# Half of the adjacency built ahead of the two weighted passes, and bias rows in wide products

## The chip, the cores and the metric

The kernel runs on one core of a Trainium2 chip. The metric is the device time of one launch in microseconds (us), the median of three runs. Names of engines: PE is TensorE (its weight loads, PEld, stand apart in the profile), DVE is VectorE, ACT is ScalarE, POOL is GpSimd, SP is SyncE.

## The reference

Four graph layers over 6250 nodes with 128 features and 106,250 edges sorted by destination. Each layer starts with `h = relu(layernorm(x))` and adds its output to `x`:

```
L0  Wij = ssp(f_ij @ W_f1 + b_f1) @ W_f2 + b_f2          # filter, one row per edge
    agg = segment_sum((h @ W_in)[idx_j] * Wij * cutoff, idx_i)
    x  += ssp(agg @ W_o1 + b_o1) @ W_o2 + b_o2
L1  z = h @ W;  e = leaky(z[src] @ a_src + z[dst] @ a_dst)   # attention
    x += segment_sum(softmax over dst of e * z[src], dst)
L2  x += relu(((segment_sum((h * deg_out^-1/2)[src], dst)) * deg_in^-1/2) @ W + b)
L3  two convolutions with edge weights ew, the same edges in both:
    out = segment_sum((z @ W)[src] * dinv[src] * ew * dinv[dst], dst) + b, then prelu
```

The last layer's three feature maps are equal, so they are computed once.

## The kernel before, in words

Edges stand in 104 chunks of 1024 (`CHUNKS`), each of 8 tiles of 128 edges (`TILES`). Nodes stand in 49 blocks of 128 (`BLOCKS`). The program is a filter stage (L0), an attention stage (L1) and three passes: pass 2 (L2, counts) and the weighted passes 3 and 4 (the two convolutions of L3), with short node stages between them. Each engine runs its own instruction list in order; semaphores tie them together. The order within a list is that in which the stages are handed to `walk` (L380): for each turn n it calls every stage function for chunk n minus that stage's lag. In the filter stage the turns run in a hardware loop of four chunks; in the attention stage they are written out.

*Filter stage.* Per chunk SP loads source and destination rows (`load_edges` L563). PE computes the first filter layer into psA (`filter_one` L1053), ACT takes abs, exp and ln of it (`filter_ssp` L856), DVE adds the parts (`filter_sum` L1446), PE computes the second layer into psB, with a product of `ones16` and `bf2_rows` for the bias ahead of each tile's product (`filter_two` L1073). PE spreads the window's node rows over the edges (`window_rows` L1061), ACT scales them into the row buffer G (`keep_rows` L865), DVE multiplies both (`messages` L1505), PE adds up edges with one source within a tile (`low_sources_summed` L1083, `high_sources_summed` L1093), ACT copies the sums to G (`sums_kept` L887). POOL scatters the 8 tiles with an accumulating indirect DMA into four sum tables (`scatter` L726, L737); each scatter waits for the one four before it. G has four buffers, so `keep_rows` waits for the scatters of the chunk four before.

*Attention stage.* POOL gathers 8 tiles of rows per chunk (L694). In each turn PE runs `per_edge` of the last chunk (L1158), a row product (L1163), `masked_scores` of this one (L1148), `sums_turned` of the chunk before the last (L1178 to L1180) and `weighted_rows` (L1170). DVE runs `new_maxima` (its last short step, L1620, releases `per_edge`), `window_onehot` (L1362), `exponents` (from L1632), `weights`, `merge` (L1670 waits for `sums_turned`) and `largest` (L1593).

*Passes.* Of each chunk's 8 tiles some are thin: POOL gathers their source rows (L712), DVE makes a weighted one-hot (L1748), PE multiplies both (L1211). The others are dense: DVE makes two one-hots (L1736 over the low 7 bits of the source, L1737 over 600 keys of block and slot), PE multiplies them (L1200), ACT copies the result into an adjacency plane (L970), and PE multiplies the whole table of 49 blocks with the planes of four chunks together (`dense_sums`, L1225), a quarter in each of the four turns after them. DVE adds the sums of each dense tile into `acc` (L1770). Pass 3 has 2 dense tiles of 8, both built in it and stored to DRAM by SP; pass 4 has 3, two of them loaded back by SP and one built.

The rest of the program by line numbers:

Of the kernel before, what the change touches and what calls it, by code (L numbers as in the profile page):

```python
# [24 lines left out]
F32 = mybir.dt.float32  # L25
# [6 lines left out]
P = 128  # L32
# [12 lines left out]
TURN = 2 * GROUP  # L45

# [32 lines left out]
class Mix:  # L79
# [3 lines left out]
    def __init__(self, n, dense, loaded, stored, counts, chunks, before):  # L83
# [3 lines left out]
        self.rows0 = before.rows0 + before.thin if before else 0  # L87
        self.made0 = before.made0 + before.built * chunks if before else 0
# [11 lines left out]
    def rows(self, use):  # L100
        return use * (16 * self.thin) + 16 * (self.rows0 * (self.chunks // ROWS))

    def indices(self, use):
        return use * 16 + 16 * (self.index * (self.chunks // ROWS))
# [9 lines left out]
def build_program(nc, a, out):  # L114
# [23 lines left out]
    STORED = 2  # L138
    mixes = {}
    for n, what in ((2, (3, 0, False, True)), (3, (2, 0, True, False)), (4, (3, STORED, False, False))):  # L140
        mixes[n] = Mix(n, *what, CHUNKS, mixes.get(n - 1))
# [6 lines left out]
    adjacency = nc.dram_tensor("adjacency", [GROUPS, P, STORED * PLANE], F32, kind="Internal").ap()  # L148
    sums_dram = [nc.dram_tensor(f"sums_{q}", [ACC, TW], F32, kind="Internal").ap() for q in range(SUMS)]

    with ExitStack() as ctx:
# [26 lines left out]
        srch = sb("srch", E_COLS, BF16)  # L178
        srcl = sb("srcl", E_COLS, BF16)
# [6 lines left out]
        assert 3 * PLANE <= behind  # L186
        dloc = [sb(f"dloc{k}", TILES) for k in range(2)]
# [54 lines left out]
        srclo = srcf  # L242
# [19 lines left out]
        zeros = rest[:, 0:ZERO]  # L262
        h7 = big[0][:, 0:BW]
# [17 lines left out]
        ex_ps = psB[:, 512 + 2 * P:512 + 2 * P + TILES]  # L281

# [44 lines left out]
        midx = [sem(f"mixed_idx{r}") for r in range(ROWS)]  # L327
        mrows = [sem(f"mixed_rows{r}") for r in range(ROWS)]
        mixed = sems("mixed", "made counted kept applied spread")
        adj_moved = [sem(f"adj_moved{g}") for g in range(2)]  # L330
# [49 lines left out]
        def walk(eng, general, over, near, every_chunk, every_step, lags, credit=False,  # L380
                 steps=BLOCKS):
# [7 lines left out]
            with eng.Else():  # L389
# [4 lines left out]
                if steps > 1:  # L394
# [117 lines left out]
        def adjacency_of(group):  # L512

            return adjacency[group] if isinstance(group, int) else \
                adjacency[bass.ds(group, 1), :, :].rearrange("o p s -> (o p) s")
# [18 lines left out]
        def _(sp):  # L534
# [60 lines left out]
            walk(sp, general, l0["over"], [(load_edges, 0), (load_window, 0)], [load_edges], [], 0, steps=1)  # L595
# [17 lines left out]
            def load_thin_indices(n):  # L613
                m = mixes[n]

                def turn(i):
                    for k in range(TURN):
                        at = Spot(i, k)
                        if m.index == 0 and at.first and k < ROWS:
                            sp.wait_ge(rows_in[at.r], 16 * TILES * (n - 1) * TURNS)  # L620
                        else:
                            sp.wait_ge(mrows[at.r], m.rows(at.use))
                        sp.dma_start(idx[at.r][:, m.dense:TILES], a["src"][:, at.from_tile(m.dense)]).then_inc(midx[at.r], 16)
                        if m.stored and k % GROUP == GROUP - 1 and not (at.first and at.g == 0):
                            store_adjacency(m, Spot(i, 0) if at.g else Spot(i - 1, GROUP))
                        if m.loaded and k == 0 and at.first:
                            load_adjacency(m, Spot(0, 0))
                            load_adjacency(m, Spot(0, GROUP))
                        elif m.loaded and k % GROUP == GROUP - 1 and not at.first:
                            load_adjacency(m, at)  # L630
                return turn

            def store_adjacency(m, at):

                sp.wait_ge(mixed["kept"], m.made(at.group * GROUP + (GROUP - 1), m.built))
                sp.dma_start(adjacency_of(at.group), dense[at.g][:, 0:STORED * PLANE]).then_inc(adj_moved[at.g], 16)

            def load_adjacency(m, at):

                if at.first:  # L640
                    sp.wait_ge(begun, m.n + 1)
                    sp.wait_ge(adj_moved[at.g], 16 * (GROUPS // 2))
                else:
                    sp.wait_ge(mixed["applied"], m.applied(at.group - 1))
# [1280 lines left out]
```

## Time and profile before

| what | us |
|---|---|
| median of 3 runs (5445.08 to 5448.41) | 5446.38 |
| profiled execution, span from first to last instruction | 5443.9 |
| PE, DVE, ACT, POOL busy in it | 4066.1, 2992.1, 1658.7, 3669.0 |
| filter stage, first scatter to the end of the last | 148.1 to about 1719 |
| attention, first gather to the last merge | 1865.8 to about 2954 |
| pass 2, pass 3, pass 4, from each first gather | 3024.0, 3826.3, 4701.2 |

Busy time is the time in which an engine executes; register, semaphore and DMA-issuing instructions are not counted. A float32 product of PE shows as two records, so 8 products give 16. POOL is busy while it writes the descriptors of an indirect DMA. The granted clock (PEclk) is the share of 2.4 GHz that PE was given. "issue" as a releaser is time in which an engine waited for nothing that the profile shows.

### The profile page before, as it was taken

To read this page: it belongs to the slowest core of one execution; us is meant where nothing else is said; L and a number is where in the kernel's file an instruction comes from. 1 tells how busy PE (TensorE), PEld (TensorE's weight loads), DVE (VectorE), ACT (ScalarE), POOL (GpSimd) and SP (SyncE) were. 2 spreads that over 40 slices of the span, in tenths; PEclk is the share of its full clock that TensorE was granted. 3 is DMA by queue.
4 is the path that set the end of the run, shared out by engine and by line. 5 is a ranking of instruction groups with operands and counts; after the bars stand their busy time and mean duration, and the time that the engine had idled before them with its cause. 6 is when DMAs were issued, how large, how long until landed. Compare 5 with 4: busy or idle time off the path is not lost.

```text
span 5443.9 us, 87969 instructions
## 1 busy us (share of the span) xinstructions
PE 4066.1 (75%) x26225; PEld 3586.0 (66%) x26225; DVE 2992.1 (55%) x10663; ACT 1658.7 (30%) x3538; POOL 3669.0 (67%) x3340
## 2 busy tenths in 40 slices
PE   2767667777775488888887578886788889588886
PEld 1655555555554377777777466665677788488886
DVE  3655555555551677777777444445455444444445
ACT  2444444444442343333333322222211111111110
POOL 0788888888885277777773577761677777377773
PEclk8777777777777688888887899998899989799997
DMA  6666666666665222222221222210343434244442
GB/s 203 129 115 115 115 115 115 115 115 115 115 106 103 59 56 56 55 55 54 54 55 26 65 54 50 50 49 25 115 143 125 144 125 140 81 153 152 143 161 83
DMA packets 405518, 531.76 MB, mean 98 GB/s; under 512 B 136751, under 2 KB 321688, under 8 KB 398520
## 3 DMA queue, kind: packets, MB, share of 16 engines
q0 software_dynamic: 199680, 221.72, 23.3%
q1 hardware_dynamic: 205496, 305.85, 17.8%
q8 instruction: 169, 2.77, 0.2%
q14 instruction: 173, 1.42, 0.1%
HBM read 374.16 MB, written 153.13 MB: 97 GB/s over the span
## 4 chain that ended last, share of the span: by engine, by line
PE 41%; DMA 16%; issue 16%; DVE 13%; POOL 9%; DVEq 2%; SPq 1%; ACT 1%; POOLq 0%; ACTq 0%
DMA sums<-G,idx 15%; POOL sums L737 9%; PE psC L1225 8%; PE psF L1225 8%; PE psC L1158 4%; PE psE L1211 4%; PE psD L1211 4%; PE psA L1148 3%; DVE S L1748 3%; PE psB L1200 2%; PE psA L1200 2%; DVE early L1737 1%; DVEq L491 1%; DVE G L1654 1%; PE psD L1163 1%
## 5 line engine op out<-in xcount | busy, mean ns | idle before, releaser
L712 POOL DMA_INDIRECT G<-table,idx x1664 | 1596.0, 959 | 846.0 <-issue 495.4
L737 POOL DMA_INDIRECT sums<-G,idx x832 | 1283.7, 1543 | 370.6 <-issue 181.2
L694 POOL DMA_INDIRECT G<-table,idx x832 | 786.2, 945 | 288.0 <-issue 256.1
L970 ACT COPY arena<-psA 128x600 f32<-128x600 f32 x312 | 205.7, 659 | 1227.8 <-PE psA L1200 1183.1
L1098 PE MATMUL psE<-arena,stage 128*128 128x128 f32 x832 | 212.9, 436 | 444.3 <-ACT G L890 444.2
L1098 PEld LDWEIGHTS psE<-arena,stage 128*128 128x128 f32 x832 | 182.6, 323 | 528.9 <-ACT G L890 528.9
L1225 PE MATMUL psC<-arena,stage 128*128 128x144 f32 (+1 forms) x3822 | 510.6, 294 | 0.0
L1225 PEld LDWEIGHTS psC<-arena,stage 128*128 128x128 f32 x3822 | 498.6, 202 | 0.0
L1225 PE MATMUL psF<-arena,stage 128*128 128x144 f32 (+1 forms) x3822 | 494.0, 288 | 0.0
L1510 DVE TENSOR_TENSOR arena<-psB,G 128x1024 f32<-128x1024 f32 x104 | 127.4, 1225 | 647.8 <-PE psB L1079 647.8
L1225 PEld LDWEIGHTS psF<-arena,stage 128*128 128x128 f32 x3822 | 482.7, 197 | 0.0
L1079 PE MATMUL psB<-early,arena 128*128 128x128 f32 x1664 | 419.2, 390 | 0.0
L1079 PEld LDWEIGHTS psB<-early,arena 128*128 128x128 f32 x1664 | 363.6, 270 | 35.1
L970 ACT COPY arena<-psB 128x600 f32<-128x600 f32 x312 | 205.6, 659 | 551.9 <-PE psB L1200 550.0
L1158 PE MATMUL psC<-mc_pair,arena 128*128 128x2 f32 x1664 | 239.7, 275 | 176.3 <-DVE mc_pair L1620 175.1
L1211 PE MATMUL psD<-S,G 128*128 128x128 f32 x1664 | 252.1, 307 | 154.7 <-issue 96.4
L1211 PEld LDWEIGHTS psD<-S,G 128*128 128x128 f32 x1664 | 232.9, 216 | 196.7 <-issue 131.1
L1158 PEld LDWEIGHTS psC<-mc_pair,arena 128*128 128x128 f32 x1664 | 230.8, 222 | 196.7 <-DVE mc_pair L1620 195.3
L1211 PE MATMUL psE<-S,G 128*128 128x128 f32 x1664 | 236.2, 294 | 142.0 <-issue 87.6
L1211 PEld LDWEIGHTS psE<-S,G 128*128 128x128 f32 x1664 | 217.2, 203 | 185.6 <-issue 114.1
L1748 DVE TENSOR_SCALAR S<-iota,dloc,ew 128x128 f32<-128x128 f32 x1144 | 312.6, 363 | 7.6
L875 ACT ACTIVATE G<-psC,cut 128x128 f32<-128x128 f32 x416 | 118.6, 368 | 648.2 <-DMA sums<-G,idx 642.2
(282 smaller groups left out, 7979.2 us busy)
## 6 DMA issues: line engine op xcount, KB each, us to landing
adjacency<-arena SPq DMA_DIRECT2D x26, 2400.0 KB, 8.5
arena<-adjacency SPq DMA_DIRECT2D x26, 2400.0 KB, 9.6
acc<-in_src_row SPq DMA_DIRECT2D x104, 512.0 KB
arena<-in_dst_row SPq DMA_DIRECT2D x104, 512.0 KB
G<-table,idx POOLq DMA_INDIRECT x2496
sums<-G,idx POOLq DMA_INDIRECT x832, 3.4
sums<-arena SPq DMA_DIRECT2D x4, 3300.0 KB, 26.4
table<-stage SPq DMA_DIRECT2D x28, 448.0 KB, 3.0
```

The source lines that it names most:

```text
L694: pool.indirect_dma_start(G[st.r][:, t * width:(t + 1) * width], None, tables[n], bass.IndirectOffsetOnAxis(ap=idx[st.r][:, t:t + 1], axis ...
L712: pool.indirect_dma_start(G[at.r][:, t * D:(t + 1) * D], None, tables[n], bass.IndirectOffsetOnAxis(ap=idx[at.r][:, t:t + 1], axis=0)).the ...
L737: pool.indirect_dma_start(sums_dram[t % SUMS], bass.IndirectOffsetOnAxis(ap=idx[st.r][:, t:t + 1], axis=0), G[st.r][:, t * TW:(t + 1) * TW ...
L970: A.copy(dense_at(at.g, m.loaded + j, k % GROUP), counts_in((k * m.built + j) % 2)).then_inc(mixed["kept"], 1)
L1079: ins = M.matmul(psB[:, t * D:(t + 1) * D], big[4][:, t * P:(t + 1) * P], W["f2"][:, :], start=False, stop=True)
L1098: ins = M.matmul(psE[:, at:at + D], same[st.k][:, t * P:(t + 1) * P], msg[st.k][:, t * D:(t + 1) * D], start=True, stop=True)
L1148: ins = M.matmul(psA[:, t * P:(t + 1) * P], hot(st)[:, t * P:(t + 1) * P], big[0][:, t * P:(t + 1) * P], start=True, stop=True)
L1158: ins = M.matmul(psC[:, 2 * t:2 * t + 2], big[1 + slot(st)][:, t * P:(t + 1) * P], mcol["pair"][slot(st)][:, 0:2], start=True, stop=True)
L1200: ins = M.matmul((psA, psB)[b][:, q * 512:q * 512 + KEYS // 2], lo, keys[:, q * (KEYS // 2):(q + 1) * (KEYS // 2)], start=True, stop=True)
L1211: ins = M.matmul((psD, psE)[at.k][:, 0:P], G[at.r][:, t * D:(t + 1) * D], S[at.k][:, t * P:(t + 1) * P], start=(t == m.dense), stop=(t == ...
L1225: ins = M.matmul(segments((psC, psF)[at.g][:, 0:m.dense * SEG], m.dense), stage[:, h * D:(h + 1) * D], segments(dense[at.g][:, 0:m.dense * ...
L1748: ins = V.tensor_scalar(S[at.k][:, t * P:(t + 1) * P], iota[:, :], dloc[at.k][:, t - m.dense:t - m.dense + 1], *(weight or (None, ALU.is_e ...
```

## The change

Both weighted passes now have 4 dense tiles of 8 (`DENSE`), and neither builds any: pass 3 and pass 4 load all four from DRAM. Three of the four are built in the filter stage (`AHEAD`) and one in the attention stage. A built tile is made by DVE (`tile_hots`), PE in two halves of 300 columns (`early_half`, `late_half`), copied by ACT (`half_kept`) into a ring of three buffers and stored by a DMA that ACT issues (`tile_stored`). For the passes ACT issues loads of 2400 KB, one for each half of the 50 blocks and each group of four chunks, into three buffers (`load_halves`); PE's products are 192 columns wide, in 16 pieces of 12 (`resident_sums`). In the filter stage psB is given up to the builds: the second layer goes into psA, its bias comes from two products of 512 columns, and the first layer of a chunk waits for the messages of the last one. The filter stage's turns are written out, its lags go from 2 to 1, and the lists are in another order.

```diff
+DENSE = 4
+AHEAD = 3
+HALVES = 3
+RING = 3
...
-    for n, what in ((2, (3, 0, False, True)), (3, (2, 0, True, False)), (4, (3, STORED, False, False))):
+    for n, what in ((2, (3, 0, False, True)), (3, (DENSE, DENSE, False, False)), (4, (DENSE, DENSE, False, False))):
...
-    adjacency = nc.dram_tensor("adjacency", [GROUPS, P, STORED * PLANE], F32, kind="Internal").ap()
+    adjacency = nc.dram_tensor("adjacency", [2, GROUPS, P, SEGS * HKEYS], F32, kind="Internal").ap()
...
-            walk(pool, general, l0["over"], [(scatter, 2)], [gather_rows, scatter, chunk_over], [], 2, credit=True, steps=1)
+            walk(pool, general, l0["over"], [(scatter, 1)], [gather_rows, scatter, chunk_over], [], 1, credit=True, steps=1,
+                 unroll=True)
...
+            def half_kept(b, q, kept, bank):
+
+                if q == 0 and b >= RING:
+                    act.wait_ge(stored[b % RING], 16 * (b // RING))
+                act.wait_ge(built["counted"], 2 * b + q + 1)
+                A.copy(kept[b % RING][:, q * HKEYS:(q + 1) * HKEYS], bank).then_inc(built["kept"], 1)
+
+            def tile_stored(b, c, t, kept):
+
+                act.wait_ge(built["kept"], 2 * b + 2)
+                act.dma_start(adjacency_at(c, t), tiles(kept[b % RING], 2)).then_inc(stored[b % RING], 16)
...
-            walk(act, general, l0["over"], [(sums_kept, 2), (filter_ssp, 0), (keep_rows, 0)], [rows_scaled, filter_ssp, sums_kept], [], 2,
-                 steps=1)
+            walk(act, general, l0["over"],
+                 [(low_sums_kept, 1), (early_tile_stored(2), 1), (filter_ssp, 0), (high_sums_kept, 1),
+                  (early_half_kept(0, 0), 0), (early_half_kept(0, 1), 0), (keep_rows, 0), (early_tile_stored(0), 0),
...
-            walk(act, general, l1["added"], [(diagonals, 0), (exps, 1), (onehot_turned, 0), (node_sums, 1)],
+            walk(act, general, l1["added"],
+                 [(diagonals, 0), (exps, 1), (late_half_kept(0, 0), 0), (late_tile_stored(0), 1),
+                  (onehot_turned, 0), (late_half_kept(0, 1), 0), (node_sums, 1)],
...
+            def load_halves(m):
+
+                for j in range(2 * GROUPS):
+                    was = j - HALVES
+                    if was >= 0 and was % 2 == 0:
+                        act.wait_ge(half_used, (m.n - 3) * GROUPS + was // 2 + 1)
+                    elif was >= 0:
+                        act.wait_ge(mixed["applied"], m.applied(was // 2 + 1))
+                    act.dma_start(halves[j % HALVES], adjacency[j % 2, j // 2]).then_inc(half_in[j % HALVES], 16)
...
             def filter_one(st):
                 pe.wait_ge(rows_at[st.r], 48 * (st.turn + 1))
-                done_before(pe, l0["ssp"], st, 1)
+                done_before(pe, l0["msg"], st, 1)
...
                 ready(pe, l0["ssp"], st)
-                done_before(pe, l0["msg"], st, 1)
+                for q in range(2):
+                    M.matmul(tiles(psA[:, q * 512:(q + 1) * 512], TILES // 2), ones16[:, :],
+                             bf2_rows[:, :].unsqueeze(1).to_broadcast([P, TILES // 2, D]), start=True, stop=False)
                 for t in range(TILES):
-                    M.matmul(psB[:, t * D:(t + 1) * D], ones16[:, :], bf2_rows[:, :], start=True, stop=False)
-                    ins = M.matmul(psB[:, t * D:(t + 1) * D], big[4][:, t * P:(t + 1) * P], W["f2"][:, :],
-                                   start=False, stop=True)
+                    ins = M.matmul(psA[:, t * D:(t + 1) * D], big[4][:, t * P:(t + 1) * P], W["f2"][:, :],
+                                   start=False, stop=t % (TILES // 2) == TILES // 2 - 1)
...
+            def early_half(j, q):
+
+                def stage_(st):
+                    b = early_tile(st.c, j)
+                    pe.wait_ge(built["hot"], b + 1)
+                    if 2 * b + q > 1:
+                        pe.wait_ge(built["kept"], 2 * b + q - 1)
...
+            def late_half(j, q):
+
+                def stage_(st):
+                    b = late_tile(st.c, j)
+                    pe.wait_ge(built["hot"], b + 1)
+                    pe.wait_ge(built["kept"], 2 * b + q)
+                    M.matmul(build_ps_2, lohots[b % 2], keyhots[b % 2][:, q * HKEYS:(q + 1) * HKEYS],
+                             start=True, stop=True).then_inc(built["counted"], 1)
...
+                def resident_sums(at, part):
+
+                    if part == 0 and not at.first:
+                        pe.wait_ge(mixed["spread"], m.spread(at.group * GROUP - GROUP, 0))
+                    for h in range(part * HIS // GROUP, min((part + 1) * HIS // GROUP, BLOCKS)):
+                        q, place = half_cut(h)
+                        j = 2 * at.group + q
+                        if place == 0:
+                            pe.wait_ge(half_in[j % HALVES], m.half_in(j, HALVES, 2 * GROUPS))
+                        ins = M.matmul(segments((psC, psF)[at.g][:, 0:SEGS * SLOTS], SEGS), stage[:, h * D:(h + 1) * D],
+                                       segments(halves[j % HALVES], SEGS)[:, :, place * SLOTS:(place + 1) * SLOTS],
+                                       start=(h == 0), stop=(h == BLOCKS - 1))
...
             walk(dve, general, l0["over"],
-                 [(filter_sum, 1), (spread_window, 0), (same_source, 1), (scatter_indices, 1), (messages, 1)],
+                 [(spread_window, 0), (scatter_indices, 1), (early_tile_hots(0), 0), (early_tile_hots(1), 0), (filter_sum, 0),
+                  (same_source, 0), (early_tile_hots(2), 0), (messages, 0)],
...
-                 [(new_maxima, 1), (window_onehot, 0), (exponents, 1), (weights, 1),
-                  (merge, 2), (largest, 0)],
+                 [(new_maxima, 1), (window_onehot, 0), (late_tile_hots(0), 0), (exponents, 1), 
+                  (weights, 1), (merge, 2), (largest, 0)],
```

The lists at three places. First PE in a chunk of the filter stage, before (the eight pairs of `filter_two` are cut to the first and the last rows; psB is its output, psE that of the sums, psC and psD that of the window rows):

```order
L1057 MATMUL psA<-arena,early 128x512 x2
L1098 MATMUL psE<-arena,stage 128x128 x4
L1078 MATMUL psB<-bf_rows,ones 128x128
L1079 MATMUL psB<-early,arena 128x128
...
L1069 MATMUL psC<-early,S 128x128 x4
L1069 MATMUL psD<-early,S 128x128 x4
L1089 MATMUL psE<-arena,stage 128x128 x4
```

and in the changed kernel, where L1184 is a half of a built tile, L1150 the wide bias and L1153 the second layer:

```order
L1163 MATMUL psE<-arena,stage 128x128 x4
L1130 MATMUL psA<-arena,early 128x512 x2
L1172 MATMUL psE<-arena,stage 128x128 x4
L1142 MATMUL psC<-early,S 128x128 x4
L1142 MATMUL psD<-early,S 128x128 x4
L1184 MATMUL psB<-arena 128x300 x4
L1150 MATMUL psA<-bf_rows,ones 128x512 x2
L1153 MATMUL psA<-early,arena 128x128 x8
L1184 MATMUL psB<-arena 128x300 x2
```

Six half products have come in, four ahead of the second layer and two behind it; the eight narrow bias products have become two wide ones.

Second PE in a turn of the attention stage, before:

```order
L1158 MATMUL psC<-mc_pair,arena 128x2 x8
L1163 MATMUL psD<-arena,ones 128x128
L1148 MATMUL psA<-arena 128x128 x8
L1178 MATMUL psF<-ident,nm_sb 128x128
L1179 MATMUL psF<-ident,nm_sb 64x128
L1180 MATMUL psF<-ident,nm_sb 66x128
L1170 MATMUL psE<-G,arena 128x132 x8
```

and in the changed kernel, where L1194 is a half of the built tile:

```order
L1256 MATMUL psC<-mc_pair,arena 128x2 x8
L1261 MATMUL psD<-arena,ones 128x128
L1194 MATMUL psB<-early 128x300
L1246 MATMUL psA<-arena 128x128 x8
L1194 MATMUL psB<-early 128x300
L1276 MATMUL psF<-ident,nm_sb 128x128
L1277 MATMUL psF<-ident,nm_sb 64x128
L1278 MATMUL psF<-ident,nm_sb 66x128
L1268 MATMUL psE<-G,S 128x132 x8
```

The two halves stand on both sides of the masked scores, ahead of the turned sums.

Third PE in pass 4, before (psB and psA take the built tile, psE and psD the thin tiles, psF and psC the dense ones):

```order
L1200 MATMUL psB<-early 128x300 x2
L1211 MATMUL psE<-S,G 128x128 x5
L1225 MATMUL psF<-arena,stage 128x144 x13
L1200 MATMUL psA<-early 128x300 x2
L1211 MATMUL psD<-S,G 128x128 x5
```

and in the changed kernel, where pass 3 has the same rows:

```order
L1311 MATMUL psD<-S,G 128x128 x4
L1338 MATMUL psC<-arena,stage 128x192 x12
L1311 MATMUL psE<-S,G 128x128 x4
L1338 MATMUL psC<-arena,stage 128x192 x13
L1311 MATMUL psD<-S,G 128x128 x4
```

The build is gone, one thin tile of five is gone (two of six in pass 3), and the dense products have grown from 144 columns (96 in pass 3) to 192.

## Rows read from the trace of the kernel before

**Rows 1.** Stretches: columns us, busy us (instructions) of each engine, clock, DMA, GB/s.
```profile
148.10:1719.50 1571.40, 1081.47 (x6142) 900.94 (x6140) 828.19 (x2863) 649.20 (x1327) 1283.66 (x832) 0.74 0.64 111
1865.80:2954.50 1088.70, 890.66 (x5824) 815.93 (x5824) 825.21 (x2706) 423.46 (x1250) 786.20 (x832) 0.82 0.25 53
3826.30:4640.60 814.30, 701.15 (x4628) 624.76 (x4628) 398.54 (x1456) 136.94 (x208) 601.82 (x624) 0.93 0.40 130
4701.20:5393.00 691.80, 578.04 (x4000) 541.26 (x4000) 308.54 (x1236) 68.01 (x105) 497.24 (x520) 0.93 0.43 142
```

**Rows 2.** Timeline, filter stage, POOL: start, us, what, [idle before it <-releaser].
```profile
899.30 1.54 POOL L737 DMA_INDIRECT sums<-G,idx  x1 [0.30 <-issue]
```

**Rows 3.** Waits, filter stage: who waited for whom, us in total, times, longest.
```profile
POOL sums L737 <- issue: 181.2, 583, 0.7
POOL sums L737 <- DMA sums<-G,idx: 104.7, 248, 2.0
```

**Rows 4.** Timeline, filter stage, ACT ahead of `keep_rows` in one chunk.
```profile
907.66 1.14 ACT L875 ACTIVATE G<-psC,cut 128x128 f32<-128x128 f32 x4 [7.25 <-DMA sums<-G,idx]
```

**Rows 5.** Groups by form: count | busy us, mean ns | idle us before <-releasers.
```profile
L1078 PE MATMUL psB<-bf_rows,ones 128*128 128x128 bf16 x832 | 227.5, 273 | 0.0
L1737 DVE TENSOR_SCALAR early<-iotak,key 128x600 f32<-128x600 f16 x312 | 171.4, 549 | 0.0
L712 POOL DMA_INDIRECT G<-table,idx x1664 | 1596.0, 959 | 846.0 <-issue 495.4 <-DMA idx<-in_src 310.3 <-PE psD L1211 29.7
L694 POOL DMA_INDIRECT G<-table,idx x832 | 786.2, 945 | 288.0 <-issue 256.1 <-DMA idx<-in_src 18.0 <-PE psE L1170 13.9
```

**Rows 6.** DMA issues: count, KB each, median us to landing.
```profile
adjacency<-arena SPq DMA_DIRECT2D x26, 2400.0 KB, 8.5
```

**Rows 7.** Timeline, attention stage, one turn of DVE and PE.
```profile
2410.41 1.95 PE L1158 MATMUL psC<-mc_pair,arena 128*128 128x2 f32 x16 [1.25 <-DVE mc_pair L1620]
...
2412.39 0.17 DVE L1632 TENSOR_TENSOR sm_zde<-G,psC 128x8 f32<-128x8 f32 x1
2412.52 2.71 PE L1148 MATMUL psA<-arena,S 128*128 128x128 f32 x16
...
2416.20 0.69 PE L1180 MATMUL psF<-ident,nm_sb 128*66 128x128 f32 x2
...
2417.00 0.29 DVE L1670 TENSOR_TENSOR acc<-tmp,psF 128x128 f32 x1
```

**Rows 8.** Waits, attention stage, same columns as rows 3.
```profile
DVE acc L1670 <- PE psF L1180: 21.9, 45, 1.1
```

**Rows 9.** Timeline, POOL, first and last gather of pass 3 (624 in all).
```profile
3826.30 1.01 POOL L712 DMA_INDIRECT G<-table,idx  x1 [114.73 <-DMA idx<-in_src]
...
4617.06 0.94 POOL L712 DMA_INDIRECT G<-table,idx  x1 [0.30 <-issue]
```

**Rows 10.** Timeline, start of pass 3, PE (a build at the low clock, first thin sums).
```profile
3826.98 2.37 PE L1200 MATMUL psA<-early 128*128 128x300 f32 x4 [2.82 <-DVE early L1737]
...
3835.53 2.90 PE L1211 MATMUL psD<-S,G 128*128 128x128 f32 x12 [4.76 <-DMA G<-table,idx]
```

**Rows 11.** Timeline, pass 4, DVE: hots of a tile, then the next instruction.
```profile
5101.73 0.34 DVE L1736 TENSOR_SCALAR early<-iota,srcf,ew 128x128 f32<-128x128 f32 x1
...
5102.42 0.22 DVE L1741 TENSOR_SCALAR dloc<-dst,first 128x5 f32<-128x5 f32 x1
```

**Rows 12.** Timeline, pass 4, PE: a build and thin sums at the full clock.
```profile
5111.92 1.17 PE L1200 MATMUL psA<-early 128*128 128x300 f32 x4
5112.93 1.28 PE L1211 MATMUL psD<-S,G 128*128 128x128 f32 x10
```

**Rows 13.** Timeline, end of pass 4, PE: 49 dense products without a break.
```profile
5374.15 12.17 PE L1225 MATMUL psF<-arena,stage 128*128 128x144 f32 x98
```

**Rows 14.** Timeline, start of pass 4: the first of five gathers, PE when they landed.
```profile
4701.22 0.94 POOL L712 DMA_INDIRECT G<-table,idx  x1 [83.21 <-DMA idx<-in_src]
...
4714.00 2.26 PE L1211 MATMUL psD<-S,G 128*128 128x128 f32 x9 [13.40 <-DMA G<-table,idx]
```

More of the change, by code:

```diff
@@ L100, in rows, with half_in @@
     def rows(self, use):
-        return use * (16 * self.thin) + 16 * (self.rows0 * (self.chunks // ROWS))
+        return use * (16 * self.thin) + 16 * ((self.rows0 + TILES) * (self.chunks // ROWS))
+    def half_in(self, j, slots, total):
+        uses = sum(1 for q in range(total) if q % slots == j % slots)
+        return 16 * ((self.n - 3) * uses + j // slots + 1)
     def indices(self, use):
-        return use * 16 + 16 * (self.index * (self.chunks // ROWS))
+        return use * 16 + 16 * ((self.index + 1) * (self.chunks // ROWS))
 class Counter:
@@ L186, in build_program @@
         assert 3 * PLANE <= behind
+        halves = [arena[:, k * SEGS * HKEYS:(k + 1) * SEGS * HKEYS] for k in range(HALVES)]
+        assert HALVES * SEGS * HKEYS <= ACC + 7 * CHUNK + TILES * (P + BLOCKS) // 2 + 2 * P
         dloc = [sb(f"dloc{k}", TILES) for k in range(2)]
@@ L241, in build_program @@
         iotak = sb("iotak", KEYS, F16)
-        srclo = srcf
+        srch = S[0][:, 0:E_COLS]
         iotak_i = big[4][:, 0:KEYS].bitcast(I32)
@@ L262, in build_program @@
         zeros = rest[:, 0:ZERO]
+        early_hots = [(b[:, 0:P], b[:, P:P + KEYS]) for b in (big[0], rest)]
+        kept_1 = [stage[:, 3 * CHUNK + k * KEYS:3 * CHUNK + (k + 1) * KEYS] for k in range(RING)]
+        kept_2 = [arena[:, behind + 5 * CHUNK + k * KEYS:behind + 5 * CHUNK + (k + 1) * KEYS] for k in range(RING)]
         h7 = big[0][:, 0:BW]
@@ L618, in turn @@
                         at = Spot(i, k)
[L619 to L622, printed above, removed]
+                        sp.wait_ge(mrows[at.r], m.rows(at.use))
                         sp.dma_start(idx[at.r][:, m.dense:TILES], a["src"][:, at.from_tile(m.dense)]).then_inc(midx[at.r], 16)
[L624 to L630, printed above, removed]
-                return turn
[L633 to L644, printed above, removed]
-                sp.dma_start(dense[at.g][:, 0:STORED * PLANE], adjacency_of(at.group)).then_inc(adj_moved[at.g], 16)
+                return turn
             for n in (2, 3, 4):
@@ L900, in _ @@
+            with act.If(general > 0):
+                pass
+            with act.Else():
+                all_stored(CHUNKS * AHEAD)
             s = nd[1]
@@ L965, in turn @@
                         at = Spot(i, k)
-                        if m.stored and k % GROUP == 0 and not at.first:
-                            act.wait_ge(adj_moved[at.g], i * 16)
                         for j in range(m.built):
```

134 lines of the change are left out of this document (100 added, 34 removed).

## The prediction

> **What bounds the kernel now.** I read the stretches by stage first, since the share of busy time mixes five stages with different limits; then the timeline and the waits of each stage that the change touches. The reader is to look in each stretch for the engine that is nearly without a break.
>
> In the filter stage that is POOL [rows 1]: 832 scatters of 1.54 us with 0.30 between them [rows 2] make 1.84 x 832 = 1531 of the 1571 us. Little else is waited for: of the 104.7 us of waits for a landing, 248 x 0.30 = 74 is the usual gap, so some 30 us are real [rows 3]. ACT sits idle 7.25 us ahead of the row copies because the G buffers are still being scattered [rows 4]; what ACT, PE and DVE do has that much room per chunk of 1571 / 104 = 15.1 us.
>
> In pass 3 it is POOL again: 624 gathers in 4617.1 - 3826.3 = 791 us, 1.27 each, against 0.94 + 0.30 = 1.25 without a wait [rows 9, 14]. Six gathers per chunk are 7.6 us. Pass 4, with five, takes 691.8 us [rows 1], which is 104 x 6.3 = 655 and its two ends.
>
> The attention stage has no such engine. POOL needs 8 x 1.25 = 10.0 us per chunk, the stage takes 1088.7 / 104 = 10.5 [rows 1]; the rest is a loop between PE and DVE, which also runs at that pace: new maxima on DVE, per-edge product, masked scores and turned sums on PE, merge and largest on DVE, and round [rows 7].
>
> **The change, part by part.** All sums are against the profiled execution (span 5443.9 us); the median of the runs is 2.5 us more.
>
> *Passes 3 and 4.* POOL issues 4 gathers per chunk: 4 x 1.25 = 5.0 us, from 7.6 and 6.3. PE loses the builds and keeps 8 records of thin sums, 8 / 10 of 1.28 = 1.0 us [rows 12], and 49 dense products for four chunks. At 144 columns those take 12.17 us [rows 13], 0.124 per record; by columns 192 make 0.166, so 98 x 0.166 = 16.2 per group, 4.05 per chunk. PE then needs 5.1 us, and is level with POOL; two engines that are level and hand over to each other lose a little, and I take 5.25, with 5.1 and 5.6 as ends. DVE drops its hots and stays below (pass 4 has 308.5 / 104 = 3.0 us busy now). Around the 104 chunks stand 9.2 us from the first gather to the first thin sums [rows 9, 10], 16.2 of dense products behind the last chunk, some 9 of adds on DVE, and 8 that I allow for the first gathers beside three loads of 2400 KB at once. A pass takes 104 x 5.25 + 42 = 588 us. Pass 3 saves 814.3 - 588 = 226, pass 4 saves 691.8 - 588 = 104: together 330 (260 to 360).
>
> The loads: a 2400 KB transfer lands in 8.5 us [rows 6]; two per group of 21 us have three buffers, so each may take some 15 us before PE waits. They stand on ACT's queue, which does nothing else in these passes, while the index loads stay on SP's, behind no big transfer any more.
>
> *Attention stage.* DVE makes the hots of one tile in 0.69 us [rows 11], PE does two halves, 1.17 us at the full clock [rows 12] and 2.37 at the low one [rows 10]. Both halves stand in the loop, ahead of the turned sums for which the merge waits. Also, PE meets the first half before its hots are there: in rows 7 DVE reaches 2412.39 with the one-hot done and would then be busy to 2413.08, while PE could go on at 2412.52: about 0.55 us of waiting. So in a turn at the full clock the turned sums come 1.17 + 0.55 = 1.7 us later, at the low one 2.4 or more (no wait, since PE is late itself). Not all of it reaches the loop: the merge waits for these sums in 45 of 104 turns only [rows 8]; in the others DVE itself is late, and grows by 0.69 less the waits for PE that vanish, so by at least 0.4. Ends 0.4 x 104 = 42 and 2.4 x 104 = 250; near the middle, since both kinds of turn are about equally frequent, I take 1.5 x 104 = 156 us. POOL, at 10.0 per chunk, has room. ACT's two copies and the store lie in its waits.
>
> *Filter stage.* DVE gets 3 x 0.69 = 2.1 us per chunk (8.0 busy now), PE six halves, 3.5 us at the full clock, less 2.2 for eight narrow bias products [rows 5] and plus about 1 for two wide ones (estimate, from the columns), ACT six copies and three DMA issues, which I put at 4 us. All that hides behind 7.25 us of waiting per chunk, if the loop keeps below 15.1 us. By hand it does, as an estimate: with messages of the last chunk done, DVE goes through window one-hot, scatter indices, two hots and the filter sum (about 8.5 us), PE through the second layer (2.4), DVE through the messages (1.2); with handovers 12.5 us. The price is then only what POOL itself loses. Three stores of 300 KB per chunk are 3 x 8.5 / 8 = 3.2 us of all DMA engines, so their share goes from 0.64 to about 0.85 and the landings that scatters wait for come later. If the 30 us of real waits grew with plain traffic it were 25 more; if each store held a scatter for its whole 1.1 us, 330. Nearest to the row: 40. Key products beside POOL add about 12 us (next paragraph), and a lag of one instead of two lets the first scatter start 10 us earlier. Sum +42 (0 to 350).
>
> A row that bears on this: gathers average 959 ns in the passes, where key products run, and 945 in the attention stage, where none does [rows 5]. 1664 x 14 ns = 23 us over 624 key products are 0.037 us for each; the filter stage's 312 then cost 12 us. The Trainium skill, SBUF — State Buffer, its note on the "DVE blocks DMA" trap, says that a DVE copy or tensor-scalar in a two-port mode locks GpSimd out for the whole instruction, so that no descriptors are written; by that rule the stage that POOL bounds would lose up to the full key product each time, which is a rival below. The trace shows a small part of it.
>
> *Elsewhere.* Pass 2 and the node stages keep their instructions: 0.
>
> Sum: -330 + 156 + 42 = -132; 5446 - 132 = 5314, so I say 5315.
>
> **Rivals.**
> *The attention loop absorbs the build* (DVE's 0.4 only): 42 instead of 156, 5200. For it: PE waits 1.25 us ahead of the per-edge product in rows 7. Against: that wait ends with DVE's maxima, and these come later too.
> *PE's clock makes the filter loop the bound.* The granted clock there is 0.74 [rows 1], between 1.2 and 2.4 GHz. PE is busy 1081.5 / 104 = 10.4 us per chunk; less 2.2, plus 1 and plus 3.5 to 7.1 it becomes 12.7 to 16.3. At 16.3 a chunk takes 1.2 us more: +125, 5440. Against: where PE has no wait left, the clock rises, as in pass 4 (0.93).
> *Key products lock POOL out* in the filter stage: 312 x 0.549 = 171 instead of 12: 5474. Against: the 0.037 us above.
> *The slower side: gathers starve beside the loads.* Place: passes 3 and 4. At the start of pass 4, with two loads in flight, five gathers took 4714.0 - 4701.2 = 12.8 us to land [rows 14], 2.56 each. A load is in flight at least 4.25 us of each chunk. At 2.56 there and 1.25 outside, a chunk takes 4.25 + (4 - 1.66) x 1.25 = 7.2 us and both passes get slower than now. The point from which the whole kernel is slower: the two passes may take 1506 - 198 = 1308 us, 654 each, 5.9 per chunk, which is reached at 1.62 us per gather beside a load. At 1.9 it is 6.45 per chunk, 713 per pass: saving 80, total 5446 - 80 + 198 = 5564. Against: outside the loads landings catch up faster than POOL issues, and four G buffers lend 20 us; in pass 4 a load is in flight a third of the time, and POOL keeps 6.3 per chunk.
> *The passes hardly get faster* because PE reads 12-column pieces slowly: then PE would be over 6 us per chunk; that comes out like the last rival and counts with it.
>
> **How the numbers follow.** Forecast 0.57 (5315), absorbed 0.15 (5200), clock 0.10 (5440), lock 0.04 (5474), starving 0.14 (5564). A measurement of this kernel tells a change of about 0.2% (11 us) from none. Faster: most of the first three, 0.79; within 0.2%: 0.04, from the clock rival's edge; slower 0.17. The range: best ends of the terms (-360 + 60 + 10) give 5155, the likely worst within the forecast (-290 + 220 + 110) 5486; 5180 to 5490 leaves out the tail of the absorbed case and the starving one.
>
> **What would show it.** Passes 3 and 4 at 5.2 to 5.4 us per chunk with PE almost without a break, dense records of 0.16 to 0.17, and index loads not waited for. Attention at 12 us per chunk, the merge waiting for the turned sums in most turns and PE for the hots. The filter stage's POOL still without a break, scatters near 1.85 apart, more of them waiting for a landing. It is wrong if POOL has gaps for the sums in the filter stage (loop too slow), if thin sums wait for rows in the passes (starving), or if attention stays below 11 us.

## The result and the profile after

The changed kernel takes 5269.09 us (5266.6 to 5284.24, 4 runs) against 5447.03: a ratio of 0.9683, 95% interval 0.9669 to 0.9696. Forecast were 5315, a gain of 132 us; measured are 178. The profiled execution has a span of 5267.4 us, 176.5 less than before. By stretches, each from its first scatter or gather to that of the next (last column: what the prediction had):

| stretch | before, us | after, us | change | forecast |
|---|---|---|---|---|
| up to the first scatter | 148.1 | 145.7 | -2.4 | |
| filter stage | 1717.7 | 1738.1 | +20.4 | +42 |
| attention stage | 1158.2 | 1299.0 | +140.8 | +156 |
| pass 2 | 802.3 | 801.3 | -1.0 | 0 |
| pass 3 | 874.9 | 655.2 | -219.7 | -226 |
| pass 4 to the end | 742.7 | 628.1 | -114.6 | -104 |

Every term has its sign. The filter stage lost half of what was forecast, the other three lie within 16 us of theirs. The stretches of the changed kernel, with the columns of [rows 1] (filter, attention, pass 3, pass 4):

```profile
145.70:1737.00 1591.30, 1316.52 (x6773) 977.14 (x6772) 1058.56 (x3494) 872.95 (x1951) 1293.03 (x832) 0.89 0.82 171
1883.80:3110.00 1226.20, 1067.35 (x6234) 952.36 (x6234) 894.76 (x2911) 491.74 (x1456) 806.95 (x832) 0.79 0.30 74
3984.10:4565.00 580.90, 526.41 (x3391) 519.37 (x3392) 232.10 (x1039) 0.94 (x1) 393.64 (x416) 0.95 0.75 268
4639.30:5222.00 582.70, 527.65 (x3394) 517.20 (x3394) 231.67 (x1031) 1.82 (x2) 392.97 (x416) 0.96 0.72 255
```

Read against [rows 1], the filter stage has PE busy for 235 us more, DVE for 230 and ACT for 224, in a stage 20 us longer; POOL's 832 scatters still set its pace. In the passes PE is busy over nine tenths of the time, and the loads keep DMA at 0.72 to 0.75.

One turn of the attention stage, answering [rows 7] (timeline: start, us, what, idle before it and its releaser):

```profile
2413.70 2.15 PE L1256 MATMUL psC<-mc_pair,arena 128*128 128x2 f32 x16 [1.25 <-DVE mc_pair L1761]
...
2415.73 0.52 DVE L1648 TENSOR_SCALAR early<-iotak,key 128x600 f32<-128x600 f16 x1
2415.85 1.21 POOL L698 DMA_INDIRECT G<-table,idx  x1 [0.30 <-issue]
...
2416.30 1.37 PE L1194 MATMUL psB<-early 128*128 128x300 f32 x2
...
2417.46 2.55 PE L1246 MATMUL psA<-arena,S 128*128 128x128 f32 x16
...
2419.85 0.67 PE L1194 MATMUL psB<-early 128*128 128x300 f32 x2
...
2421.03 0.43 PE L1278 MATMUL psF<-ident,nm_sb 128*66 128x128 f32 x2
...
2421.57 0.29 DVE L1811 TENSOR_TENSOR acc<-tmp,psF 128x128 f32 x1 [0.64 <-PE psF L1278]
```

From the per-edge product to the merge it is 2421.57 - 2413.70 = 7.87 us; in [rows 7] it was 2417.00 - 2410.41 = 6.59. The 1.28 between them is about the price of a mean turn: from first to last gather the stage went from 10.16 to 11.47 us per chunk, 1.31 more. Both L1194 stand inside that stretch. Up to the masked scores (L1246) this turn is 3.76 - 2.11 = 1.65 us longer. From there to the merge it is 0.37 shorter, although the second half stands there: PE's granted clock in the turned sums was 1.00 here (2420.3 to 2421.5) and 0.50 in the turn before the change (2415.0 to 2416.9), and the last of them took 0.43 us for 0.69. The waits of that stage show the same (who waited for whom, us, times, longest):

```profile
DVE acc L1811 <- PE psF L1278: 143.0, 102, 2.3
...
PE psB L1194 <- DVE early L1648: 77.3, 41, 64.9
```

The merge waited 21.9 us in 45 turns [rows 8]; now in 102, and for 143 us. PE's wait for the hots (the one-hots of the tile that is built) is one of 64.9 at the start of the stage and 12.4 us in the 40 others: small.

POOL's waits over passes 3 and 4:

```profile
POOL G L716 <- DMA idx<-in_src: 276.3, 42, 115.1
POOL G L716 <- issue: 240.0, 766, 3.2
POOL G L716 <- PE psD L1311: 3.7, 12, 0.3
POOL G L716 <- PE psE L1311: 3.7, 12, 0.3
```

POOL never really waits for PE (0.3 is its usual gap). Of the 276.3 us two waits are the starts of the passes, 113.4 and 115.1; the other 40 hold 47.8, of which 40 x 0.30 = 12 is the usual gap: some 36 us are lost on index loads.

### The profile page after: what moved, and what is told of

Read it like the earlier page. It is cut to its first block, busy times and chain, and to the rows that moved or that the text cites. A ratio compares the mean times of both kernels' runs of the same rounds, so it can differ in the third digit from the quotient of the medians.

```text
span 5267.4 us, 85399 instructions
## 1 busy us (share of the span) xinstructions
PE 4238.4 (80%) x25393; PEld 3656.3 (69%) x25393; DVE 3045.3 (58%) x10870; ACT 1746.7 (33%) x4058; POOL 3386.3 (64%) x3028
## 3 DMA queue, kind: packets, MB, share of 16 engines
q1 hardware_dynamic: 198008, 177.89, 12.3%
## 4 chain that ended last, share of the span: by engine, by line
PE 45%; DMA 17%; issue 15%; DVE 11%; POOL 7%; DVEq 1%; ACT 1%; SPq 1%; POOLq 0%; ACTq 0%
DMA sums<-G,idx 16%; PE psC L1338 8%; PE psF L1338 8%; POOL sums L741 7%; PE psA L1246 6%; PE psB L1194 4%; PE psD L1311 3%; PE psE L1311 3%; PE psC L1323 3%; PE psF L1323 3%; PE psC L1256 3%; DVE S L1888 2%; DVEq L509 1%; DVE early L1877 1%; PE psD L1261 1%
## 5 line engine op out<-in xcount | busy, mean ns | idle before, releaser
L716 POOL DMA_INDIRECT G<-table,idx x1352 | 1283.2, 949 | 822.1 <-issue 506.5
L741 POOL DMA_INDIRECT sums<-G,idx x832 | 1293.1, 1554 | 378.7 <-issue 183.0
L698 POOL DMA_INDIRECT G<-table,idx x832 | 807.0, 970 | 402.5 <-issue 239.5
L1184 PE MATMUL psB<-arena 128*128 128x300 f32 x1248 | 399.9, 445 | 207.7 <-ACT stage L907 204.2
L1338 PE MATMUL psC<-arena,stage 128*128 128x192 f32 x2548 | 437.1, 329 | 0.0
L1338 PE MATMUL psF<-arena,stage 128*128 128x192 f32 x2548 | 432.2, 328 | 0.0
L1184 PEld LDWEIGHTS psB<-arena 128*128 128x128 f32 x1248 | 219.7, 197 | 306.2 <-issue 272.2
L1256 PE MATMUL psC<-mc_pair,arena 128*128 128x2 f32 x1664 | 228.6, 268 | 132.3 <-DVE mc_pair L1761 132.3
L1627 DVE TENSOR_TENSOR arena<-psA,G 128x1024 f32<-128x1024 f32 x104 | 127.4, 1225 | 308.4 <-issue 212.4
L1311 PE MATMUL psD<-S,G 128*128 128x128 f32 x1352 | 196.3, 293 | 132.2 <-DMA G<-table,idx 46.7
L907 ACT COPY stage<-psB 128x300 f32<-128x300 f32 x624 | 243.0, 433 | 161.2 <-PE psB L1184 157.0
L1194 PE MATMUL psB<-early 128*128 128x300 f32 x416 | 219.7, 624 | 77.6 <-DVE early L1648 77.3
L1910 DVE TENSOR_TENSOR acc<-acc,psC 128x12 f32 x572 | 96.3, 168 | 308.1 <-PE psC L1338 140.3
L991 ACT ACTIVATE arena<-ident,G 128x128 f32<-128x128 f32 x832 | 254.1, 390 | 10.6 <-DMA G<-table,idx 10.5
```

Of the source, the lines that this page charges most:

```text
L698: pool.indirect_dma_start(G[st.r][:, t * width:(t + 1) * width], None, tables[n], bass.IndirectOffsetOnAxis(ap=idx[st.r][:, t:t + 1], axis ...
L716: pool.indirect_dma_start(G[at.r][:, t * D:(t + 1) * D], None, tables[n], bass.IndirectOffsetOnAxis(ap=idx[at.r][:, t:t + 1], axis=0)).the ...
L741: pool.indirect_dma_start(sums_dram[t % SUMS], bass.IndirectOffsetOnAxis(ap=idx[st.r][:, t:t + 1], axis=0), G[st.r][:, t * TW:(t + 1) * TW ...
L991: ins = A.activation(big[0][:, t * P:(t + 1) * P], ident[:, :], ACT.Copy, scale=G[st.r][:, t * TW + ZS:t * TW + ZS + 1])
L1184: M.matmul(build_ps_1[q], lo, keys[:, q * HKEYS:(q + 1) * HKEYS], start=True, stop=True).then_inc(built["counted"], 1)
L1194: M.matmul(build_ps_2, lohots[b % 2], keyhots[b % 2][:, q * HKEYS:(q + 1) * HKEYS], start=True, stop=True).then_inc(built["counted"], 1)
```

## The experiments

Times on the chips of the experiments lay 0.1% above those of the first runs, so kernels are compared by their ratio to the kernel before (0.9683 for the change). Stages are read from first to last scatter or gather, where the changed kernel has 1588.6 (filter), 1191.1 (attention), 539.1 and 540.8 us (passes), and the kernel before 1568.0 and 1055.3 for the first two.

### Where the halves stand

PE's list, then ACT's:

```diff
-[(per_edge, 1), (late_half(0, 0), 0), (masked_scores, 0), (late_half(0, 1), 0), (sums_turned, 2), (weighted_rows, 1)]
+[(per_edge, 1), (masked_scores, 0), (sums_turned, 2), (late_half(0, 0), 0), (weighted_rows, 1), (late_half(0, 1), 0)]
-[(diagonals, 0), (exps, 1), (late_half_kept(0, 0), 0), (late_tile_stored(0), 1), (onehot_turned, 0), (late_half_kept(0, 1), 0), (node_sums, 1)]
+[(diagonals, 0), (late_half_kept(0, 1), 1), (exps, 1), (late_tile_stored(0), 1), (onehot_turned, 0), (late_half_kept(0, 0), 0), (node_sums, 1)]
```

> The two halves of the built tile leave the stretch of PE's list between the per-edge product and the turned sums: one now stands behind the turned sums, the other behind the weighted rows, where PE waits 1.25 us for the new maxima in each turn. The work is the same. Theory (place): the attention stage lost its 1.3 us per chunk (10.16 to 11.47) because the merge waits for the turned sums; it goes back to 10.2 to 10.6 us per chunk, 5140 to 5180 us in all. Rival (amount): PE and its granted clock are the bound, wherever the halves stand: above 11.2 per chunk, above 5240. Rival (hots): DVE's 0.69 us per chunk are most of it: about 10.9, 5210.

Measured: 5134.34 us, ratio 0.9420 (0.9404 to 0.9435). The attention stage takes 1056.5 us, 10.17 per chunk, with the same instructions in it. Its turn and the merge's wait:

```profile
2419.58 1.95 PE L1256 MATMUL psC<-mc_pair,arena 128*128 128x2 f32 x16 [0.43 <-DVE mc_pair L1761]
...
2421.69 3.17 PE L1246 MATMUL psA<-arena 128*128 128x128 f32 x16
...
2426.01 0.67 PE L1194 MATMUL psB<-early 128*128 128x300 f32 x2
2426.28 0.29 DVE L1811 TENSOR_TENSOR acc<-tmp,psF 128x128 f32 x1
2426.52 1.96 PE L1268 MATMUL psE<-G,arena 128*128 128x132 f32 x16
...
2428.32 0.67 PE L1194 MATMUL psB<-early 128*128 128x300 f32 x2
```

```profile
DVE acc L1811 <- PE psF L1278: 21.1, 33, 2.7
```

One half lies behind the turned sums, the other where PE had waited 1.25 us for the new maxima. That wait is down to 0.43 in this turn, and over the stage to 83.6 us from 132.3 in the changed kernel; the merge waits as little as before the change. The place was the price, 134.6 of the stage's 135.8 us: with the same products PE is no bound here, though it needs less time for them (958 us for 1037, at a clock of 0.83 for 0.79). What the halves still cost the loop of PE and DVE below POOL's pace can't be seen.

```diff
-[(new_maxima, 1), (window_onehot, 0), (late_tile_hots(0), 0), (exponents, 1), (weights, 1), (merge, 2), (largest, 0)]
+[(new_maxima, 1), (window_onehot, 0), (exponents, 1), (weights, 1), (late_tile_hots(0), 0), (merge, 2), (largest, 0)]
```

> As the kernel with the halves moved, and DVE makes the hots behind the weights, just ahead of the merge, and no longer ahead of the exponents. If the hots delay the exponents and by them the loop, another 0.2 to 0.5 us per chunk go, 20 to 50 us in all. If DVE has no part in the loop there, the time is that of the kernel with the halves moved, within 10 us.

Measured: 5121.67 us, ratio 0.9394 (0.9377 to 0.9411), 12.7 us less than with the halves alone; the stage takes 1044.2 us. That fits neither number of the expectation. POOL's gathers of the stage (count, busy us, mean ns, idle), of the changed kernel, with the halves moved, and with the hots moved too, tell why:

```profile
L698 POOL DMA_INDIRECT G<-table,idx x832 | 807.0, 970 | 402.5 <-issue 239.5 <-PE psE L1268 145.6 <-DMA idx<-in_src 17.5
```

```profile
L698 POOL DMA_INDIRECT G<-table,idx x832 | 801.9, 964 | 273.7 <-issue 250.4 <-DMA idx<-in_src 18.2 <-PE psE L1268 5.2
```

```profile
L698 POOL DMA_INDIRECT G<-table,idx x832 | 791.7, 952 | 271.1 <-issue 245.2 <-DMA idx<-in_src 17.7 <-PE psE L1268 8.2
```

With the halves out of the way POOL issues without a break and is the bound, and then the length of its instructions counts: 801.9 - 791.7 = 10.2 of the 12.3 us that the stage lost. A gather that begins while the key product (L1648, DVE's 600-column one-hot) runs lasts longer (2415.85 in the turn above: 1.21 us against 0.94). Counted over the stage, 92 gathers begin so in the changed kernel and take 1.18 us on average; with the halves moved it is 53, at 1.16, and 49 already under way take 1.02; with the hots behind the weights it is 33, at 1.04.

### All four tiles in the filter stage

```diff
-AHEAD = 3
+AHEAD = 4
-RING = 3
+RING = 4
+early_half(3, 0..1), early_half_kept(3, 0..1), early_tile_hots(3) at the ends of the filter stage's lists; late_* gone
```

> All four tiles are built in the filter stage, with a ring of four buffers; the attention stage has its old lists. Theory (room): POOL's scatters still bound the filter stage, where ACT waits 2 to 6 us per chunk for G buffers; a fourth tile costs 10 to 40 us there, the attention stage goes back to 10.16 us per chunk and gives back 136: 5140 to 5175 us. Rival (traffic): three tiles of stores made the 21 us that the filter stage lost, and DMA busy at 0.82 has little left; the fourth costs 50 or more: above 5185. Rival (loop): PE and ACT become the bound at 16.3 us per chunk: the filter stage 110 us longer, about 5245.

Measured: 5189.82 us, ratio 0.9519 (0.9503 to 0.9535). The attention stage is back at 1052.3 us, but the filter stage takes 1635.3, 46.7 more than with three tiles. The waits of its POOL:

```profile
POOL sums L741 <- issue: 173.5, 545, 2.1
POOL sums L741 <- DMA sums<-G,idx: 169.3, 286, 2.2
POOL sums L741 <- ACT G L900: 84.7, 1, 84.7
```

The waits for a landing went from 112.3 us (three tiles, 247 waits) to 169.3. What goes beyond the usual gap of 0.30 grew from 112.3 - 247 x 0.30 = 38 to 169.3 - 286 x 0.30 = 84, which is nearly all of the 46.7. The room theory missed its 10 to 40 us, the loop rival its 110; the traffic rival (50 or more, above 5185 in all) comes nearest. The landings themselves got slower: where a trace has them (208 of the 832 scatters) their median is 4.4 us here, 4.0 to 4.1 with three tiles (halves_last, halves_last_hots, narrow_bias) and 3.4 before the change. No run makes the fourth tile without its stores, so that these are the cause is not shown.

### Indices of the passes loaded once

```diff
+thin_idx = [G[q][:, 0:E_COLS // 2].bitcast(I32) for q in range(2)]
+sp.dma_start(thin_idx[q], a["src"][:, q * IDX:(q + 1) * IDX]).then_inc(idx_all, 16)   # q = 0, 1, once, ahead of pass 3
-sp.dma_start(idx[at.r][:, m.dense:TILES], a["src"][:, at.from_tile(m.dense)]).then_inc(midx[at.r], 16)   # passes 3 and 4
```

> The source indices of all chunks are loaded once ahead of pass 3, into the halves of two G buffers that the four dense tiles leave free; no index load stands in passes 3 and 4. Theory: POOL's 5.20 us per chunk are 5.00 and its waits for index loads at every fourth chunk, 20 and 27 us in the two passes; they go to 5.00 to 5.05, and some 3 us at each start: 5215 to 5235 us. Rival: PE with 5.0 us of products per chunk is as late, and the wait is only renamed: less than 15 us, POOL waiting for the thin sums.

Measured: 5238.42 us, ratio 0.9608 (0.9592 to 0.9624). Both passes now run at 5.00 us per chunk:

```profile
3989.10:4508.00 518.90, 489.58 (x3199) 483.54 (x3200) 226.43 (x984) 0.00 (x0) 392.42 (x416) 0.97 0.80 293
4626.70:5145.70 519.00, 490.29 (x3200) 484.13 (x3201) 222.37 (x979) 0.00 (x0) 392.54 (x415) 0.97 0.77 280
```

That is 20.2 and 21.8 us less than in the changed kernel, and 4 x (0.945 + 0.30) = 4.98 says that it is POOL's own pace. PE, busy for 490 of 519 us, is close behind but does not bind: POOL's waits for the thin sums in pass 3 are 23 gaps of the usual length. The ratio fell by 0.0075, or 41 us, so the passes' 42 are the whole gain; the 3 us expected at each start did not come (114.6 us of waiting ahead of pass 3, 113.4 in the changed kernel).

### Both mended: a faster kernel

The halves and the hots moved, and the indices resident:

> The halves and the hots moved in the attention stage, and the indices resident in passes 3 and 4. The gains lie in different stages: 5121.7 less 31 to 40 gives 5082 to 5091 us, with the attention stage at 10.05 us per chunk, which is POOL's eight gathers, and the passes at 5.00, which is POOL's four. If they shared a cause, less: above 5105.

Measured: 5072.63 us, ratio 0.9302 (0.9289 to 0.9315); filter 1585.6, attention 1043.3, passes 518.7 and 518.8. That is 9 us below the expected range. Stage by stage the gains are those seen alone (attention 1044.2, passes 518.9 and 519.0), so their causes are apart.

### What the filter stage lost

```diff
-act.dma_start(adjacency_at(c, t), tiles(kept[b % RING], 2))
+act.dma_start(adjacency_at(c, t)[:, :, 0:few], tiles(kept[b % RING], 2)[:, :, 0:few])   # few = 8 from chunk 8 on; the passes' loads alike from the fourth on
```

> The builds are made as before, but from the third group of chunks on only 8 of 300 columns of each half are stored, and from the fourth load on only 8 columns are loaded, so the two passes multiply stale planes. Theory (traffic) for the filter stage, which went from 1568 to 1589 us between its first and last scatter: without the stores most of the 21 us go, 1568 to 1575. Rival (port): key products on DVE lengthen POOL's instructions: 1585 or more. For the passes: if the loads delay the index loads, POOL goes to 5.00 us per chunk; if gathers and index loads were late by themselves, 5.2 stays.

```diff
-V.tensor_scalar(keys, iotak[:, :], key[:, at], None, ALU.is_equal)
+V.tensor_scalar(keys[:, 0:cols], iotak[:, 0:cols], key[:, at], None, ALU.is_equal)   # cols = 8 in the filter stage but for two tiles
```

> In the filter stage the key products are 8 columns wide instead of 600 but for the first two, so the built tiles are wrong; all other work and all traffic stays. Theory (port, small): scatters last 1.554 us on average against 1.543 before, 9 us in all, from these products: that goes, 9 to 13 us less. Rival (lock): POOL is locked out for the whole product, hidden so far as a wait: 20 us or more less. Rival (traffic): POOL's durations do not change, within 4 us.

> Both cuts at once: the stores of three tiles per chunk and the loads of the passes cut to 8 columns, and the key products of the filter stage to 8 columns, so the built tiles are wrong. Each cut alone left the filter stage at 1583 to 1584 us from first to last scatter (1568 before the change; 1581 to 1590 in six kernels with the same builds). Theory (swallowed): POOL's shorter instructions only wait longer for landings as long as stores delay these; both together give 1568 to 1574. Rival (the loop): neither is the cause, and it stays at 1580 or more.

```diff
+if st.c < 2 * GROUP:   # around early_half_kept, early_tile_stored, early_half and early_tile_hots
```

> The filter stage builds and stores tiles only in the first two groups of chunks; behind these its lists are those of the changed kernel without hots, halves, copies and stores, with psA for both layers, wide bias and a lag of one. The passes load small pieces from the fourth load on and multiply stale planes; the attention stage is as changed. Theory: the builds cost what the filter stage lost, by the key products beside POOL and by later landings: 1565 to 1570 us from first to last scatter. Rival (the new order): the single lag and the shared psA cost it, and 1580 or more stays.

Measured from first to last scatter: small stores 1582.9, small key products 1584.3, both 1567.0, no builds 1571.7; before the change 1568.0. The kernels with all builds took 1580.7 to 1590.4, each in one profiled execution, so either cut alone is within what they differ by, and both together are not. In all: ratios 0.9572 (0.9557 to 0.9587), 0.9689 (0.9674 to 0.9704), 0.9556 (0.9537 to 0.9575) and 0.9564 (0.9548 to 0.9580), of which the three with small loads hold a gain in the passes too. The stretch of each, in this order:

```profile
148.90:1731.80 1582.90, 1314.20 (x6773) 974.59 (x6772) 1062.38 (x3494) 874.84 (x1951) 1292.65 (x831) 0.89 0.69 117
```

```profile
147.50:1731.80 1584.30, 1299.01 (x6774) 964.95 (x6772) 970.65 (x3494) 873.99 (x1951) 1282.38 (x832) 0.90 0.84 171
```

```profile
146.80:1713.80 1567.00, 1294.80 (x6774) 963.18 (x6772) 965.93 (x3494) 873.83 (x1951) 1282.71 (x832) 0.90 0.70 118
```

```profile
147.90:1719.60 1571.70, 1213.45 (x5621) 924.78 (x5620) 846.94 (x2918) 675.55 (x1375) 1282.78 (x831) 0.74 0.67 116
```

POOL's scatters (count, busy us, mean ns, idle) in the changed kernel, with small stores, with small key products and with both:

```profile
L741 POOL DMA_INDIRECT sums<-G,idx x832 | 1293.1, 1554 | 378.7 <-issue 183.0 <-DMA sums<-G,idx 112.3 <-ACT G L900 82.1
L741 POOL DMA_INDIRECT sums<-G,idx x832 | 1294.2, 1556 | 375.2 <-issue 176.0 <-DMA sums<-G,idx 114.0 <-ACT G L900 85.2
L741 POOL DMA_INDIRECT sums<-G,idx x832 | 1283.9, 1543 | 385.3 <-issue 168.7 <-DMA sums<-G,idx 131.4 <-ACT G L900 83.4
L741 POOL DMA_INDIRECT sums<-G,idx x832 | 1284.2, 1544 | 367.1 <-issue 161.8 <-DMA sums<-G,idx 122.2 <-ACT G L900 83.2
```

Small key products give POOL 9.2 us of its instructions back, but its idle time without the wait at the start (the one for ACT) grows from 296.6 to 301.9: 5 of the 9 us become waiting, mostly for landings. With small stores alone that idle time is 290.0, with both 283.9, and the whole loss is gone. So the key products lengthen POOL's instructions. That the stores delay the landings is seen where the key products are small: there, cutting the stores takes 18 us of idle time. The medians of the landings fit: 3.6 us with both cuts and 3.4 without builds, against 4.0 to 4.1 with all builds. Each cut alone shows little of what both give; why, beyond these two columns, was not looked into. The single lag and the shared psA cost nothing that can be seen (1571.7 without builds). Passes 3 and 4 took 521.6 and 518.8 us with the small loads: the index loads had been late because of the big ones, though these stand on another queue.

```diff
-2 products of 512 columns for the bias ahead of filter_two
+8 products of 128 columns, one ahead of each tile's product
```

> The second layer's bias comes again from eight products of 128 columns, one ahead of each tile's product; all else stays. PE gets 2.2 us per chunk for it and loses the two wide ones, some 1 us. Theory (room): the filter stage is POOL's, so the time is the same within 10 us. Rival (loop): the loop over PE, ACT and DVE is nearly as long as POOL's 15.2 us, and 1.2 us more show in part or in full: 30 to 125 us longer.

Measured: 5278.41 us, ratio 0.9686 (0.9671 to 0.9702): the same; the filter stage took 1580.7, PE 25 us more in all (1341.5 for 1316.5), 0.24 per chunk and not the 1.2 expected. So the time is the same, as expected, but the rival of a loop nearly as long as POOL's was tried with a fifth of the load that was meant.

## Why the prediction was right, point by point

- *Passes.* The sum (330 against 334) was right, in part by luck: the pace was met and its reason was not. "Two engines that are level and hand over to each other lose a little, and I take 5.25": measured 5.20, but the 0.2 above POOL's 5.00 is no handover. It is the index loads, of which the prediction said that they stand "behind no big transfer any more". They left the big loads' queue and were late all the same, as long as the loads were big. The kernel with resident indices shows both: 5.00, and no loss to PE. Dense records came at 0.17 us each, as worked out:

```profile
4299.11 4.07 PE L1338 MATMUL psF<-arena,stage 128*128 128x192 f32 x24
```

- *Attention.* The mechanism was right: both halves ahead of the turned sums, paid in the loop, the merge waiting. The term of 1.5 us per chunk measured 1.31. Its part "about 0.55 us of waiting" for the hots was too large: 12.4 us over the stage. The halves in the turn shown take 1.37 + 0.67 = 2.04 us. "The attention stage has no such engine" was misread: the 10.5 us per chunk hold the end of the stage behind the last gather. From first to last gather it was 10.16, against POOL's 10.0, and 785.3 us of instructions and 831 gaps of 0.30 leave 21 of the 1055.3. So POOL set the pace before the change, and the loop does since: POOL's 145.6 us of waits for psE, shown above, were 13.9 [rows 5].
- *Filter.* The cover held: the waits of ACT for free G buffers shrank from 642.2 / 104 = 6.2 us per chunk (the 7.25 of [rows 4] is one chunk's) to 217.6 / 104 = 2.1, and POOL stayed the bound. The term of +40 for stores and +12 for key products was too large together: 20.6 from first to last scatter. POOL's instructions grew by 1293.1 - 1283.7 = 9.4 us, near the 12 from [rows 5]; by subtraction the stores make up the rest, about 11 and not 40. Waits for a landing grew in length (104.7 to 112.3 us), not in number (248 and 247). The earlier start for the lag of one, worth 10, was 2.4.
- *The price of a key product.* "0.037 us for each" came near for the filter stage (9.4 / 312 = 0.030), but it is an average over where the products happen to fall: in the attention stage, where the prediction put nothing, it was (807.0 - 786.2) / 104 = 0.20.
- *Rivals.* "Absorbed" failed on the place of the halves, and would have come true with another order of the same list. PE's clock did not bind the filter loop: it rose from 0.74 to 0.89 with the builds (0.74 without them), so the added products ran at a better rate than feared. Gathers did not starve beside the loads: POOL's waits for free G buffers in both passes are 24 gaps of the usual length, and PE waited for landed rows four times, at the starts of the passes. (By the prediction's own formula its 5.9 us per chunk is reached at 1.58 us per gather, not 1.62.)
- *"Lock" at 171 us.* The measured 9.4 in the filter stage refute the price, not the lock. The Trainium skill, SBUF — State Buffer, the "DVE blocks DMA" trap, tells of a lock for the whole DVE operation; the trace agrees in part: POOL waits for the product's end, but not always. In the changed kernel's attention stage 80 gathers begin 0.10 to 0.15 us into a product; their median is 1.21 us, and they end 0.82 us after it. With the hots behind the weights ten begin 0.20 to 0.25 into it and six 0.30 to 0.35; these take 1.12 and 0.98, and end 0.82 after it too. Eight that begin in the first 0.05 us of a product (halves moved) keep their 0.94. The price is small in the filter stage because only 63 of the 832 scatters begin within a product, at 0.08 us each; of the 202 under way when one begins most keep their length, and the mean is 0.02 more.

## What to carry to other kernels

A product that fits into an engine's idle time by length must also stand where that time is: find what ends the loop's longest wait and put new work behind it in the list, not ahead of it. Work beside a bound engine can cost through two channels that cover each other (here longer instructions and later landings); remove both at once before calling either free. A small transfer can be late beside big ones though it has a queue of its own, so load small tables once, ahead of the big traffic.

## What the runs showed of the hardware that was not expected

- A POOL instruction that writes descriptors waits for the end of a 600-column DVE comparison when it begins 0.1 to 0.4 us into it: 0.27 us at most of such starts in the changed kernel's attention stage, where the two ran in phase (the gather began about 0.13 us after the key product, as at 2415.85) and the mean gather went from 945 ns [rows 5] to 970. With the hots behind the weights the mean was 952, so the product's place in DVE's list decides.
- The granted clock of the filter stage was 0.74 with PE busy for 1081 or 1213 us in some 1570, 0.89 with 1317 in 1591, 0.94 with 1366 in 1635 (four tiles). In the attention stage it went the other way with the change, from 0.82 with 891 us in 1089 to 0.79 with 1067 in 1226, so busy time alone does not tell it.
- Index loads of 2 KB, asked for as soon as the gathers of the chunk four before have landed, came too late in 40 places while 2400 KB loads were in flight on another queue, 36 us in all; with loads of 8 columns the passes went at 5.03 and 5.00 us per chunk.
